# Attention with residual and layer norm: operand splits moved from GpSimd to ScalarE and VectorE, one high part ahead of exp, the last product by halves of the features

## What was changed

ScalarE makes the high part of the output weights (`wout_high`) and VectorE the low parts of values and weights; GpSimd makes neither. At tile 2 of a head ScalarE makes the first half of the high part of the group of 330 columns before exp instead of after it. Around the first group's start some instructions change places, and its product waits for two evacuations less. The second half of the last product runs all key tiles for one half of the features, then for the other, and its split and projection follow by feature halves; the last layer norm is done in lots of 6, 2, 1, 1 and 1 tiles instead of 8, 1, 1 and 1. Semaphore names, the new arguments of two calls and empty lines are cut from the diff.

```diff
 # GpSimd
-            def split_v(h, half):
-                k0, k1 = HALVES[half]
-                pool.wait_ge(v_hi, 2 * h + half + 1)
-                nc.gpsimd.tensor_tensor(v2[1][:, k0:k1, :], vraw[:, k0:k1, :], v2[0][:, k0:k1, :].bitcast(FP32),
-                                        ALU.subtract).then_inc(v_lo, 1)
-            def split_wo(h):
...
-                for c in range(DC):
-                    nc.gpsimd.tensor_tensor(wo2[0][:, c, :], wo_raw[:, c, :],
-                                            zeros[:, :, :].rearrange("p c n -> p (c n)"), ALU.add).then_inc(wo_hi, 1)
-                pool.wait_ge(wo_hi, DC * (h + 1))
-                nc.gpsimd.tensor_tensor(wo2[1][:, :, :], wo_raw[:, :, :], wo2[0][:, :, :].bitcast(FP32),
-                                        ALU.subtract).then_inc(wo_ready, 1)
...
-                if t in (4, 5) and h > 0:
-                    split_v(h, t - 4)
-                if t == 5:
-                    split_wo(h)
 # ScalarE
+            def wout_high(h):
+                act.wait_ge(wo_loaded, 16 * (h + 1))
+                if h == 0:
+                    spilled_all(act)
+                else:
+                    act.wait_ge(y_done, GROUPS * h)
+                nc.scalar.activation(wo2[0][:, :, :], wo_raw[:, :, :], ACT.Copy).then_inc(wo_hi, 1)
...
                 if i == V_SOON:
+                    values_high(0, 0)
                     for n in behind[1:]:
                         evacuate(n)
                     behind = ()
-                    values_high(0, 0)
                     high(0, 0)
+                if t == 2 and h > 0:
+                    high(begun(i + 1), 0)
                 exp(i)
+                if t == (2 if h == 0 else 5):
+                    wout_high(h)
...
-                if t % 2 == 0 and t >= 2 and i not in (V_SOON, END) and begun(i + 1) >= 0:
+                if t % 2 == 0 and t >= 4 and i not in (V_SOON, END) and begun(i + 1) >= 0:
                     high(begun(i + 1), 0)
...
-            deviation(0, LAST_TILES[0])
-            product_high(g)
+            deviation(0, 6)
+            def last_high(d):
+                act.wait_ge(half_done, d + 1)
+                act.wait_ge(y_done, g)
+                nc.scalar.activation(o2[0][:, d, 0:COLS[-1]], o_ps[:, d, 0:COLS[-1]], ACT.Copy).then_inc(o_hi, 1)
+            last_high(0)
+            last_high(1)
+            deviation(6, LAST_TILES[0])
 # VectorE
-            def values_low(half):
+            def values_low(h, half):
                 k0, k1 = HALVES[half]
-                dve.wait_ge(v_hi, half + 1)
+                dve.wait_ge(v_hi, 2 * h + half + 1)
                 nc.vector.tensor_tensor(v2[1][:, k0:k1, :], vraw[:, k0:k1, :], v2[0][:, k0:k1, :].bitcast(FP32),
                                         ALU.subtract).then_inc(v_lo, 1)
+            def wout_low(h):
+                dve.wait_ge(wo_hi, h + 1)
+                nc.vector.tensor_tensor(wo2[1][:, :, :], wo_raw[:, :, :], wo2[0][:, :, :].bitcast(FP32), ALU.subtract
+                                        ).then_inc(wo_ready, 1)
...
-                if V_SOON <= i < END:
+                if V_SOON <= i < END and i != V_SOON + 1:
                     turn_blocks(i - 1)
...
                 if i == V_SOON + 1:
-                    values_low(1)
+                    values_low(0, 1)
+                    low(0, 1)
+                    turn_blocks(i - 1)
...
+                if i == 2:
+                    wout_low(0)
                 if (t == 0 or t % 2 == 1 and t >= 3) and begun(i) >= 0:
-                    low(begun(i), 1)
+                    if i != V_SOON + 1:
+                        low(begun(i), 1)
...
+                if t in (3, 4) and h > 0:
+                    values_low(h, t - 3)
+                if t == 5 and h > 0:
+                    wout_low(h)
...
-            def last_low(b):
-                n0 = b * P
-                n1 = min(n0 + P, COLS[-1])
-                dve.wait_ge(o_hi, GROUPS * H)
-                nc.vector.tensor_tensor(o2[1][:, :, n0:n1], o_ps[:, :, n0:n1], o2[0][:, :, n0:n1].bitcast(FP32),
+            def last_low(d, n0, n1):
+                dve.wait_ge(o_hi, GROUPS * H + d)
+                nc.vector.tensor_tensor(o2[1][:, d, n0:n1], o_ps[:, d, n0:n1], o2[0][:, d, n0:n1].bitcast(FP32),
                                         ALU.subtract).then_inc(o_lo, 1)
...
-            for n in (3, 4, 5):
+            for n in (3, 4):
                 residual(n)
                 statistics(LOTS[n], n + 1)
-            finish(0, 0, LAST_TILES[0])
-            for b in range(3):
-                last_low(b)
+            finish(0, 0, 6)
+            residual(5)
+            last_low(0, 0, COLS[-1])
+            statistics(LOTS[5], 6)
+            last_low(1, 0, P)
+            last_low(1, P, COLS[-1])
+            finish(1, 6, LAST_TILES[0])
 # TensorE
                     if g == 0:
-                        pe.wait_ge(v_free, V_PIECES)
+                        pe.wait_ge(v_free, V_PIECES - 2)
...
+            def attend_last(g):
+                c, (k0, k1) = COLS[-1], HALVES[1]
+                pe.wait_ge(pt_lo, 2 * g + 2)
+                pe.wait_ge(end_lo, 3)
+                for d in range(DC):
+                    for k in range(k0, k1):
+                        rows = min(P, N - k * P)
+                        high, low = (p[0:rows, k, 0:c] for p in (pt_hi_t, pt_lo_of(g)))
+                        for n, (a, p) in enumerate(((0, high), (0, low), (1, high))):
+                            last = nc.tensor.matmul(o_ps[:, d, 0:c], v2[a][0:rows, k, d * P:(d + 1) * P], p,
+                                                    start=False, stop=k == k1 - 1 and n == 2)
+                    last.then_inc(half_done, 1)
...
                 if g > 0:
                     pe.wait_ge(y_added, g)
+                else:
+                    pe.wait_ge(v_free, V_PIECES)
...
-            def project_rows(b):
+            def project_rows(b, d):
...
-                pe.wait_ge(o_lo, GROUPS * H + b)
+                pe.wait_ge(o_lo, GROUPS * H + (d if b == 0 else 2 * d))
...
-                for n, (d, (a, p)) in enumerate((d, ab) for d in range(DC) for ab in TERMS):
+                for n, (a, p) in enumerate(TERMS):
                     last = nc.tensor.matmul(ps[0:n1 - n0, bank:bank + D], o2[a][:, d, n0:n1], wo2[p][:, d, :],
-                                            start=n == 0, stop=n == 5)
-                last.then_inc(y_done, 1)
+                                            start=d == 0 and n == 0, stop=d == 1 and n == 2)
+                if d == 1:
+                    last.then_inc(y_done, 1)
...
-            attend(g, HALVES[1][0], TILES)
-            for b in range(3):
-                project_rows(b)
+            attend_last(g)
+            for d in range(DC):
+                for b in range(3):
+                    project_rows(b, d)
```

More of the change, by code:

```diff
@@ L236, in program @@
         moved_last = [sem(f"moved_last{b}") for b in range(2)]
-        pt_hi, pt_lo, av_done = sem("pt_hi"), sem("pt_lo"), sem("av_done")
+        pt_hi, pt_lo, av_done, half_done = sem("pt_hi"), sem("pt_lo"), sem("av_done"), sem("half_done")
         o_hi, o_lo, y_done, y_added = sem("o_hi"), sem("o_lo"), sem("y_done"), sem("y_added")
@@ L498, in split_q @@
                 nc.gpsimd.tensor_tensor(lo, src, hi.bitcast(FP32), ALU.subtract).then_inc(q_ready, 1)
-            def split_v(h, half):
-                k0, k1 = HALVES[half]
-                pool.wait_ge(v_hi, 2 * h + half + 1)
-                nc.gpsimd.tensor_tensor(v2[1][:, k0:k1, :], vraw[:, k0:k1, :], v2[0][:, k0:k1, :].bitcast(FP32),
-                                        ALU.subtract).then_inc(v_lo, 1)
-            def split_wo(h):
-                pool.wait_ge(wo_loaded, 16 * (h + 1))
-                if h > 0:
-                    pool.wait_ge(y_done, GROUPS * h)
-                for c in range(DC):
-                    nc.gpsimd.tensor_tensor(wo2[0][:, c, :], wo_raw[:, c, :],
-                                            zeros[:, :, :].rearrange("p c n -> p (c n)"), ALU.add).then_inc(wo_hi, 1)
-                pool.wait_ge(wo_hi, DC * (h + 1))
-                nc.gpsimd.tensor_tensor(wo2[1][:, :, :], wo_raw[:, :, :], wo2[0][:, :, :].bitcast(FP32),
-                                        ALU.subtract).then_inc(wo_ready, 1)
             split_q(0)
@@ L835, in _ @@
                         split_k(h + 1, c)
-                if V_SOON <= i < END:
+                if V_SOON <= i < END and i != V_SOON + 1:
                     turn_blocks(i - 1)
                 if i == V_SOON:
-                    values_low(0)
+                    values_low(0, 0)
                     low(0, 0)
                 if i == V_SOON + 1:
-                    values_low(1)
+                    values_low(0, 1)
+                    low(0, 1)
+                    turn_blocks(i - 1)
                 if i == END:
@@ L937, in _ @@
             for b in range(3):
```

(2 more changed lines are left out.)

## The computation

```python
# x: 1354 x 256, adj: 1354 x 1354, all float32; h = 8 heads of 256 features
q = (x @ Wq).reshape(h, n, d)
k = (x @ Wk).reshape(h, n, d)
v = (x @ Wv).reshape(h, n, d)
a = einsum('hnd,hmd->hnm', q, k) * d**-0.5 + adj + adj
mask = adj == 0.0
a = softmax(where(mask, -1000000.0, a), axis=-1)
a = where(mask, 0.0, a)
out = einsum('hnm,hmd->hnd', a, v).transpose(1, 0, 2).reshape(n, h * d)
y = x + out @ Wout
return (y - mean(y)) / sqrt(var(y) + 1e-5)      # over the features
```

## Baseline

| What | Before |
|---|---|
| Median of 3 runs (lowest, highest) | 945.32 us (945.24, 945.35) |
| The profiled execution's own time | 946.91 us |
| Its span | 945.1 us |
| TensorE (PE) busy | 918.7 us, 97% |
| VectorE (DVE) busy | 629.7 us, 67% |
| ScalarE (ACT) busy | 518.3 us, 55% |
| GpSimd (POOL) busy | 417.8 us, 44% |
| GpSimd, split of values | 14 instructions, 45.3 us |
| GpSimd, splits of output weights | 24 instructions, 34.0 us |
| PE waiting for the probabilities' low part | 6.6 us in 16 waits, the longest 2.1 us |
| PE waiting for q's low part | 2.0 us, once |
| PE waiting for the last product's low part | 1.8 us, once |
| Mean granted TensorE clock | 0.995 |

### One profiled run, no edit

The page is one execution under the profiler, slowest core; times in us unless marked ns, Lnnn a source line. Parts: engine busy times, 40 slices in busy tenths (PEclk is TensorE's granted clock), DMA queues, the critical chain, the costliest instruction groups (busy, mean ns, idle before and its releaser), DMA issues.

```text
span 945.1 us, 14703 instructions
## 1 busy us (share of the span) xinstructions
PE 918.7 (97%) x5605; PEld 842.0 (89%) x5605; DVE 629.7 (67%) x832; ACT 518.3 (55%) x595; POOL 417.8 (44%) x553
## 2 busy tenths in 40 slices
PE   6999999998999999999999999999999999999996
PEld 6999988877989999999999999999999999999986
DVE  5634241128677877786778677777778776868767
ACT  4333354447556656655675566466556646656551
POOL 0001011036444844594467356636654675448520
PEclk9999999999999999999999999999999999999998
DMA  8699997775989697979777978798878978895951
GB/s 299 240 376 364 352 363 255 255 211 143 285 209 254 149 264 186 250 158 261 201 229 166 273 201 219 192 274 175 229 208 220 200 232 233 187 228 123 224 92 59
DMA packets 176701, 213.59 MB, mean 226 GB/s; under 512 B 124248, under 2 KB 145286, under 8 KB 174584
## 3 DMA queue, kind: packets, MB, share of 16 engines
q1 hardware_dynamic: 161784, 184.02, 66.4%
q0 software_dynamic: 14848, 28.64, 16.2%
HBM read 110.70 MB, written 42.29 MB: 162 GB/s over the span
## 4 chain that ended last, share of the span: by engine, by line
PE 81%; DVE 8%; ACT 4%; issue 3%; DMA 3%; POOL 0%; SPq 0%; DVEq 0%; ACTq 0%
PE ps L1027 30%; PE ps L1004 28%; PE ps L970 13%; PE ps L984 6%; PE ps L1040 4%; DVE pt_lo L799 4%; DVE den L777 2%; DMA qraw<-q_spill 2%; ACT pt_hi L639 1%; ACT prob L621 1%; DMA land<-in_wk 1%; ACT o_hi L647 0%; PE ps L1089 0%; DVE z L911 0%; ACT eabs L623 0%
## 5 line engine op out<-in xcount | busy, mean ns | idle before, releaser
L1027 PE MATMUL ps<-pt_hi,v_hi 128*128 128x256 f32 (+3 forms) x880 | 255.4, 290 | 6.6 <-DVE pt_lo L799 6.6
L1027 PE MATMUL ps<-pt_hi,v_lo 128*128 128x256 f32 (+3 forms) x880 | 254.0, 289 | 0.0
L1027 PE MATMUL ps<-pt_lo,v_hi 128*128 128x256 f32 (+3 forms) x880 | 253.8, 288 | 0.0
L540 POOL DMA_DIRECT2D pt_lo<-turned x320 | 197.8, 626 | 85.5 <-PE ps L1027 54.8
L621 ACT ACTIVATE prob<-prob,nmin 128x1354 f32<-128x1354 f32 x88 | 125.8, 1429 | 189.2 <-DVE nmin L769 188.4
L1004 PE MATMUL ps<-k_hi,q_hi 128*128 128x512 f32 x528 | 195.0, 369 | 2.0 <-POOL q_lo L498 2.0
L1004 PE MATMUL ps<-k_lo,q_hi 128*128 128x512 f32 x528 | 195.0, 369 | 0.0
L1004 PE MATMUL ps<-k_hi,q_lo 128*128 128x512 f32 x528 | 193.9, 367 | 0.0
L495 POOL TENSOR_TENSOR q_hi<-qraw,zeros 128x256 fp32r<-128x256 f32 x88 | 71.2, 809 | 251.4 <-PE ps L1004 212.5
L1027 PEld LDWEIGHTS ps<-pt_hi,v_hi 128*128 128x128 f32 (+1 forms) x880 | 166.8, 190 | 10.0 <-issue 10.0
L1027 PEld LDWEIGHTS ps<-pt_lo,v_hi 128*128 128x128 f32 (+1 forms) x880 | 166.8, 190 | 0.0
(11 more groups left out here) (96 smaller groups left out, 1259.0 us busy)
## 6 DMA issues: line engine op xcount, KB each, us to landing
edge<-e_spill SPq DMA_DIRECT2D x85, 677.0 KB, 6.2
pt_lo<-turned SPq DMA_DIRECT2D x192, 88.0 KB, 4.9
pt_lo<-turned POOLq DMA_DIRECT2D x192, 88.0 KB, 4.4
kraw<-k_spill SPq DMA_DIRECT2D x8, 1354.0 KB, 8.2
qraw<-q_spill SPq DMA_DIRECT2D x8, 1354.0 KB, 12.1
v_spill<-v_out SPq DMA_DIRECT2D x40, 256.0 KB, 3.6
vraw<-v_spill SPq DMA_DIRECT2D x8, 1280.0 KB
e_spill<-edge SPq DMA_DIRECT2D x11, 677.0 KB, 9.3
```

Of the source, the lines that this page charges most:

```text
L540: pool.dma_start(dst[SQ * q:SQ * q + SQ, 0:nb, a * WIDE[j]:a * WIDE[j] + w], src[SQ * a:SQ * a + SQ, q:BLOCKS:4, 0:w]).then_inc(moved_last ...
L1027: last = nc.tensor.matmul(o_ps[:, d, 0:c], v2[a][0:rows, k, d * P:(d + 1) * P], p, start=k == 0 and n == 0, stop=k == TILES - 1 and n == 2)
```

## Forecast, written ahead of the run

TensorE was taken to bound the kernel, busy 918.7 of 945.1 us. Start 2.5, seven later heads 3.3 and end 0.9 sum to 6.7, so 945.3 - 6.7 = 938.6 us, range 936.5 to 941.0.

## On the chip

New time over old: 1.0045, so close to no change.

The changed kernel took 951.95 us (median of 12 runs, 948.7 to 953.6) against 946.51 us (12 runs, 945.24 to 950.82) for the kernel before, measured beside it: a ratio of 1.0045 with a 95% interval of 1.0028 to 1.0062. It is slower by about 0.45%. Its profiled execution took 952.06 us, with a span of 950.1 us.

What follows compares the result with a forecast made beforehand.

Steps and rivals of the forecast that it cites:

- The step that failed first: the high part ahead of exp: Seven later heads: TensorE's 0.21 us wait for the five-tile group loses some 0.8 us of lead time and goes.
- The step that failed second: 2.5 us won at the start: Start of attention: TensorE's waits of 1.27 and 2.11 us for the probabilities' low part shrink, together 2.5 us.
- a shorter first wait: Start of attention: the 1.27 us wait loses one evacuation ahead of the values' high part, about 0.4 us.
- The second wait of 2.11 us: Start of attention: with turn and denominator behind, the low part ends some 4 us sooner and the whole 2.11 goes.
- What was right: the splits: Seven later heads: TensorE's 0.26 us wait, beside VectorE's 3.26 us denominator and GpSimd's values split, goes by about 3 us.
- a little more: Seven later heads: a small unsized gain for restarting the pipeline, on top of 7 x 0.47 = 3.3 us.
- What was right in direction: the end: End: halves hide TensorE's 1.77 us wait for the low output; VectorE's chain starts some 0.7 us sooner, 0.9 us gained.
- The case named for a slower kernel: Seven heads: three splits (4.3 us) stand before the low part, 1.4 us each, 10 lost, 948.5 us; chance slower 0.03.

## Afterwards

### Why the prediction of a faster kernel was wrong

The forecast was 945.3 - 6.7 = 938.6 us, faster with a chance of 0.92. The kernel became 0.45% slower, outside the range of 936.5 to 941.0. The cause is transfers that the forecast did not follow: the shuffle that feeds the high part moved ahead of exp, and the loads for the second head. With the high part of the group of 330 columns put back behind exp, and the second head's values loaded behind q instead of ahead of it, the changed kernel took 938.71 us against 947.12 us for the kernel before, ratio 0.9913 [0.9896, 0.993]. Alone, the first edit gave 0.998 [0.9968, 0.9993] and the second 0.9993 [0.998, 1.0006], against 1.0045 for the change as it is. So the first edit is worth about 0.65% (6 us) and the second 0.5% (5 us), each to some 2 us by the intervals, and both together 1.3% (12.5 us), by differences of these ratios. The first undoes a part of the change. The second does not: the kernel before has the same order of loads, and the second edit was not tried in it. So how much of the 8.4 us by which the twice edited kernel beats the one before belongs to the change is not shown, and that its 938.71 us lie so near the forecast is chance; the terms below came out otherwise.

- **The step that failed first: the high part ahead of exp.** The forecast said that TensorE's wait of 0.21 us before the group of 330 columns "loses some 0.8 us of lead time" by this order and goes in each of seven heads. It did not ask when the input of the high part lands. SyncE needs 8.73 us to issue the eight moves of its half of the shuffle (280.77 to 289.50 in the second head after), and the last of them lands 5.7 us after its issue began. ScalarE stood 3.68 us for it, with exp behind it in its order, and exp started at 296.10 where the row minimum had been ready at 293.77. That delay runs on through the product's high and low part to TensorE, which waited 0.3 to 1.7 us at tile 3 of six heads, 4.9 us in all; and of the 0.21 us that were to go, 0.17 to 0.19 stayed. This same order put alone into the kernel before made that kernel slower, 952.85 us against 947.88, ratio 1.0077. The trace of the kernel before could have told it:

```profile
277.38 8.75 SPq L401 DMA_DIRECT2D pt_lo<-turned  x8
...
290.44 1.43 ACT L621 ACTIVATE prob<-prob,nmin 128x1354 f32<-128x1354 f32 x1 [2.86 <-DVE nmin L769]
...
292.52 1.57 ACT L639 ACTIVATE pt_hi<-pt_lo 128x1650 fp32r<-128x1650 f32 x1
```

  The moves were issued until 286.1, the last of them from some 285.5, and the moves of this group (132 KB each) took 5.7 us from issue to landing in the median of that profile. That makes some 291 us for the last, an estimate, behind the start of exp at 290.44. Behind exp, the high part did not wait there; ahead of it, it had to.

- **The step that failed second: 2.5 us won at the start, counted to the end.** Of these, 0.4 us were for a shorter first wait, and did not come: the values' low part began 0.4 us sooner against the scores, but VectorE took 2.01 us for it instead of 1.59, and the wait stayed at 1.27. The second wait of 2.11 us did go, and with it the half-rate clock that had followed it (mean 0.76 between 229 and 235 us), which the forecast had not counted. VectorE's bias of tile 8 in the first head (counted from 0) began 4.26 us sooner (242.93 against 247.19), 3.8 of them won since the first scores. But the loads for the second head, which go out from SyncE one behind the other, did not come sooner. That of q may go out when GpSimd has split the last of the first head's q. This was done at 244.40 instead of 248.67, yet SyncE reached the load at 249.91, as late as before (249.43): it had stood 6.61 us in the issue of the values' load, which took 2.53 before. q then took 19.83 us to land instead of 18.43, and was there at 269.7 instead of 267.9. The edge rows, also issued behind the values, held up VectorE and so k's low part until 268.3. TensorE stood 7.85 us, where it had stood 2.0 before; the granted clock fell to 0.50, and the scores behind took 5.80 instead of 3.97 us. A lead of some 4 us had become a lag of 3 (these scores ended at 277.4 instead of 274.0). With the values' load (1.35 MB) issued behind, q's load landed 14.8 us after its issue instead of 19.8, and the wait was gone. The Trainium skill, "DMA: Bandwidth & Descriptors", section "Queues, rings and completion order", states that on each DMA engine the descriptors of an issuer's queue are consumed in order. By that, what is issued ahead delays what follows, and the trace agrees with the 14.8 and 19.8 us. What stretched the issue of the values' load from 2.53 to 6.61 us was not settled. With the order at the start put back instead, TensorE waited 2.01 us for q and the clock stayed up, but the kernel took 950.34 us against 947.88, ratio 1.0045, no less than the change by that measure: the high part ahead of exp cost it the lead again, with a wait of 2.05 us in the third head.

- **What was right: the splits.** VectorE takes the values' and weights' low parts without harm. With the high part back behind exp, a head took 90.41 us against 90.89 before, 0.5 us less. The forecast had 0.26 from this source, and "a little more" for restarting: the wait of 0.26 us that went had kept neighbouring matmuls 0.58 us apart instead of 0.14, so the term was right in kind and too small. The 3.26 us that VectorE spent on a denominator of one column while GpSimd split values are now at most 0.22. The Trainium skill, "SBUF — State Buffer", section "SBUF: two separate sides", calls the port that VectorE and GpSimd share an exclusive lock held for a whole instruction. The trace agrees, with 3.26 us beside GpSimd's split of 3.50, both ending at 320.7, and 0.22 without it. The values' splits themselves took 3.24 us on GpSimd and 1.76 on VectorE (mean and median of one).

- **What was right in direction: the end.** The last projection waited 0.16 us instead of 1.77. From the start of the last turn of the rows to the end of the span it took 23.8 us (926.26 to 950.1) instead of 25.1 (919.98 to 945.1), where 0.9 us less were forecast. The 1.3 us are not a firm size: with the end as before and only the high part moved ahead of exp the same stretch took 24.4 us, and 23.5 to 24.4 in the four other kernels with the new end, one trace each.

- **The case named for a slower kernel was another one.** It had VectorE's new splits stand in the way of TensorE (948.5 us). The direction came true, the mechanism did not: with the splits left where the change put them, the kernel was faster than before as soon as the order ahead of exp was undone.

### What to carry to other kernels

Before an instruction is moved ahead of another on an in-order engine, look up when its input lands, the time to issue every move included, and not only when the engine is idle: here an early place turned a late input into a wait of 3.68 us for exp and all that stood behind it. And a lead won in one stage counts only up to the next thing that does not move with it; here that was the loads behind one another in SyncE's queue, and the lead came back as a wait of 7.85 us with a lower clock behind it. The engine that a wait is put down to is the one that came last: taking it away would have left the next, here k's low part some 3 us earlier. Where a wait on a transfer is already in the profile before, however short, every gain ahead of it is to be booked against that transfer until its place in the queue is changed.

### What was unexpected of the hardware

SyncE's issue of a transfer is not a fixed cost. The eight moves of one shuffle took 7.3 us to issue in the changed kernel (from 230.38) and 19.0 us when they stood behind the loads of k, the values and q (from 251.12); one load of the values took 0.61 us in the median and 6.61 us there. The transfers issued there land late too: VectorE stood 8.40 us before the bias of the first head's last tile, until 265.5, where in the kernel before it stood only for TensorE's scores. With the values loaded behind, it did not stand for a load there either. The bias needs scores and edge rows. The scores were done, as TensorE had gone on to the next product and ended it at 263.8, so by elimination it was the edge rows, whose load SyncE had begun to issue at 247.45.
